# Attention heads turned in 32 by 32 blocks on VectorE instead of by products on TensorE

## The edit

The weighted sum now writes its four groups 128 columns apart, so that bank 6 is a grid of 32 by 32 blocks. VectorE turns all blocks in place of the grid into `heads_q` (two instructions), takes the reciprocal of the sums into the bank, multiplies, and turns the blocks back, in layer 0 into the upper half of the bank and in layer 1 straight into `heads_b`. The heads then lie in another order on the partitions, and the output weights are loaded in that order, by 8 transfers each instead of one. The six products on TensorE and the copy to `heads_t` are gone, and in layer 1 the second copy too; in layer 0 it stays as the copy that makes the high part. VectorE's pieces stand earlier in the step than its normalising did. The bank is set to 1.0 once.

```diff
--- before.py
+++ after.py
@@ -41,6 +41,7 @@
 MASKED = float(2 ** 30)
 EPS = 1e-5
 LARGEST = 3.0e38
+BLOCKS = 16
 
 
 class Step:
@@ -183,10 +184,16 @@
                 sp.dma_start(sin[:, n:n + 1], s.partition_broadcast(P)).then_inc(small_loaded, 16)
             for n in range(3):
                 sp.dma_start(k_in[n][:, :, :], chunked(a[f"L0_ffn_k{n}"])).then_inc(k_loaded, 16)
-            for w in "kvqo":
+            for w in "kvq":
                 for n, name in enumerate((f"L0_xattn_w_{w}", f"L1_xattn_W{w}")):
                     dst = raw[w, n] if w in "kv" else m["w" + w][n]
                     sp.dma_start(dst[:, :, :], chunked(a[name])).then_inc(raw_loaded if w in "kv" else weights_loaded, 16)
+            for n, name in enumerate(("L0_xattn_w_o", "L1_xattn_Wo")):
+                rows = a[name].rearrange("(c n j d) e -> n j d c e", c=KC, n=2, d=DK)
+                for half in range(2):
+                    for j in range(4):
+                        at = QUAD * j + DK * half
+                        sp.dma_start(m["wo"][n][at:at + DK, :, :], rows[half, j]).then_inc(weights_loaded, 16)
             for n, b in enumerate((a["L0_xattn_b_o"], a["L1_xattn_bo"])):
                 sp.dma_start(m["bo"][n][:, :], b.partition_broadcast(S)).then_inc(weights_loaded, 16)
 
@@ -195,7 +202,7 @@
             empty = m["nobody"][:, :].bitcast(F32)
             sp.dma_start(rows, empty.unsqueeze(1).to_broadcast([P, 14, m["nobody"].shape[1]])
                          ).then_inc(m["experts_cleared"], 16)
-            sp.wait_ge(weights_loaded, 96)
+            sp.wait_ge(weights_loaded, 320)
 
         @block.gpsimd
         def _(pool):
@@ -247,7 +254,7 @@
             dve.tensor_scalar(w0_parts[:, :, :], k_in[0][:, :, :], factors[:, 0:1], factors[:, 1:2],
                               ALU.mult, ALU.subtract).then_inc(w_step, 1)
             dve.tensor_scalar(w[2][:, :, :], k_in[2][:, :, :], 2.0, -1.0, ALU.mult, ALU.add)
-            dve.wait_ge(weights_loaded, 96)
+            dve.wait_ge(weights_loaded, 320)
             for n in range(2):
                 dve.tensor_scalar(m["wo"][n][:, :, :], m["wo"][n][:, :, :], m["gate"][:, n:n + 1], None, ALU.mult)
                 dve.tensor_scalar(m["bo"][n][:, :], m["bo"][n][:, :], m["gate"][0:S, n:n + 1], None, ALU.mult)
@@ -530,11 +537,10 @@
         max_parts = sb("max_parts", [S, 2, P], F16)
         max_t = many(2, sb, "max_t", [H // 2, S], F16)
         probs = sb("probs", [CK, UNITS, GT], F32)
-        heads_t = sb("heads_t", [P, GT], F32)
-        inverse = sb("inverse", [S, H], F32)
-        heads_q = sb("heads_q", [S, H, DK], F32)
+        heads_q = sb("heads_q", [P, BLOCKS, QUAD], F32)
+        heads_n = sb("heads_n", [P, BLOCKS, DK], F32)
         if layer:
-            heads_n = sb("heads_n", [P, KC, S], F32)
+            heads_b = sb("heads_b", [P, KC, P], F32)
         else:
             heads_high, heads_low = sb("heads_high", [P, KC, S], F16), sb("heads_low", [P, KC, S], F16)
             wo_high, wo_low = sb("wo_high", [P, KC, D], F16), sb("wo_low", [P, KC, D], F16)
@@ -577,9 +583,9 @@
         rows_scored, rows_maxed = sem("rows_scored"), sem("rows_maxed")
         parts_ready, max_turned, max_ready = sem("parts_ready"), sem("max_turned"), sem("max_ready")
         scored, exped, masked, weighted = sem("scored"), sem("exped"), sem("masked"), sem("weighted")
-        heads_ready, heads_turned, inverted, normed = (sem("heads_ready"), sem("heads_turned"), sem("inverted"),
-                                                       sem("normed"))
-        turned_back, back_high_ready, back_ready = sem("turned_back"), sem("back_high_ready"), sem("back_ready")
+        heads_turned, inverted, normed, turned_back = (sem("heads_turned"), sem("inverted"), sem("normed"),
+                                                       sem("turned_back"))
+        back_high_ready, back_ready = sem("back_high_ready"), sem("back_ready")
         wo_split = sem("wo_split")
         projected, summed = sem("projected"), sem("summed")
         ended = ExitStack()
@@ -589,6 +595,8 @@
         score_bank = m["bank"][3:6]
         head_bank = m["bank"][6]
         work_bank = m["bank"][7]
+        inverse = head_bank[:, 0:BLOCKS]
+        back_bank = head_bank[:, KC * P:2 * KC * P].rearrange("p (c t) -> p c t", c=KC)
         HALF = UNITS // 2
         HH = H // 2
         pool_units = POOL_UNITS
@@ -958,25 +966,10 @@
                     else:
                         pe.wait_ge(exped, UNITS * d.value + i + 1)
                     for j in range(4):
-                        last = pe.matmul(head_bank[QUAD * j:QUAD * (j + 1), t * S:(t + 1) * S],
+                        last = pe.matmul(head_bank[QUAD * j:QUAD * (j + 1), t * P:t * P + S],
                                          values[d.two][:, k, 4 * t + j, :], probs[:, i, j * S:(j + 1) * S],
                                          start=k == 0, stop=k == CH - 1, tile_position=(0, QUAD * j))
                 last.then_inc(weighted, 1)
-
-            def turn_heads(e):
-                pe.wait_ge(heads_ready, e.value + 1)
-                for t in range(NT):
-                    last = pe.transpose(head_bank[0:S, t * P:(t + 1) * P], heads_t[:, t * S:(t + 1) * S], ident[:, :])
-                last.then_inc(heads_turned, 1)
-
-            def turn_heads_back(e):
-
-                pe.wait_ge(normed, e.value + 1)
-                for c in range(KC):
-                    last = pe.transpose(head_bank[:, c * S:(c + 1) * S],
-                                        heads_q[:, :, :].rearrange("q h r -> q (h r)")[:, c * P:(c + 1) * P],
-                                        ident[0:S, 0:S])
-                last.then_inc(turned_back, 1)
 
             def project(e, x):
                 pe.wait_ge(back_ready, e.value + 1)
@@ -989,7 +982,7 @@
                     pe.wait_ge(wo_split, 2)
                 for c in range(KC):
                     if layer:
-                        last = pe.matmul(work_bank[0:S, 0:D], heads_n[:, c, :], m["wo"][layer][:, c, :],
+                        last = pe.matmul(work_bank[0:S, 0:D], heads_b[:, c, 0:S], m["wo"][layer][:, c, :],
                                          start=c == 0, stop=c == KC - 1)
                         continue
                     for n, (part, w) in enumerate(((heads_high, wo_high), (heads_high, wo_low), (heads_low, wo_high))):
@@ -1027,15 +1020,11 @@
                 rows(7, 8)
                 units(5)
                 rows(9)
-                if e.exists(B):
-                    turn_heads(e)
                 units(6, 7)
                 if x.exists(B):
                     make_values(x, p, e, (2,))
                 rows(10)
                 units(8)
-                if e.exists(B):
-                    turn_heads_back(e)
                 units(9)
                 rows(11)
                 if x.exists(B):
@@ -1144,11 +1133,6 @@
                         if d.exists(B):
                             weigh_up(d, e, i)
 
-                if e.exists(B):
-                    act.wait_ge(weighted, e.value + 1)
-
-                    wait(act, heads_turned, e.value)
-                    act.activation(heads_t[:, :], head_bank[:, 0:GT], ACT.Copy).then_inc(heads_ready, 1)
                 if d.exists(B):
                     copy_maxima(d, 1)
                 units(0)
@@ -1169,15 +1153,11 @@
                 if x.exists(B):
                     copy_values(x, e, (2,))
                 units(8)
-                if e.exists(B):
+                if e.exists(B) and not layer:
                     act.wait_ge(turned_back, e.value + 1)
 
                     wait(act, projected, e.value)
-                    turned = head_bank[:, 0:KC * S].rearrange("p (c t) -> p c t", c=KC)
-                    if layer:
-                        act.activation(heads_n[:, :, :], turned, ACT.Copy).then_inc(back_ready, 1)
-                    else:
-                        act.activation(heads_high[:, :, :], turned, ACT.Copy).then_inc(back_high_ready, 1)
+                    act.activation(heads_high[:, :, :], back_bank[:, :, 0:S], ACT.Copy).then_inc(back_high_ready, 1)
                 units(9)
                 if layer:
                     keep_routes(s)
@@ -1194,6 +1174,7 @@
         def _(dve):
 
             dve.memset(max_parts[:, :, HH:], 0.0)
+            dve.memset(head_bank[:, :], 1.0)
             if not layer:
                 dve.tensor_scalar(wo_high[:, :, :], m["wo"][layer][:, :, :], W_SCALE, None, ALU.mult).then_inc(wo_split, 1)
                 dve.wait_ge(wo_split, 1)
@@ -1278,16 +1259,32 @@
                 cols = slice(HH * half, HH * (half + 1))
                 dve.tensor_scalar(max_parts[:, half, 0:HH], row_max[:, cols], -1.0, None, ALU.mult).then_inc(parts_ready, 1)
 
+            def turn_heads(e):
+
+                dve.wait_ge(weighted, e.value + 1)
+                blocks = head_bank[:, :].rearrange("p (c n b q) -> p c n b q", c=KC, n=2, q=QUAD)
```

(40 more changed lines are left out.)

## The computation

```python
# B=32 batch elements, S=112 queries, S2=375 keys, D=256, 16 heads of 16
q, k, v = split_heads(norm(x) @ w_q), split_heads(ctx @ w_k), split_heads(ctx @ w_v)
scores = einsum('bhqd,bhkd->bhqk', q, k) / sqrt(16)
scores = where(mask == 0, -1e9, scores)
attn = softmax(scores, axis=-1)
per_head = einsum('bhqk,bhkd->bhqd', attn, v)
concat = per_head.transpose(0, 2, 1, 3).reshape(b, -1, 256)
x = x + tanh(g) * (concat @ w_o + b_o)
```

## Where the time went without the edit

| | before |
|---|---|
| median of 3 runs | 1668.11 us (1665.64 to 1669.58) |
| the profiled execution: time, span | 1674.53 us, 1672.9 us |
| PE busy in the span | 1477.8 us (88%) |
| DVE busy | 1088.6 us (65%) |
| ACT busy | 816.9 us (49%) |
| POOL busy | 887.9 us (53%) |
| mean granted TensorE clock | 0.956 |

### Profiler output for the unedited kernel

How to read it: one execution, slowest core, us unless ns; L and a number is a source line. 1 busy time by engine, 2 the same in 40 slices (tenths; PEclk the granted TensorE clock), 3 DMA queues, 4 the chain that set the end, 5 groups by cost and what they waited for, 6 DMA issues and landing times. The chain is left out here.

```text
span 1672.9 us, 41172 instructions
## 1 busy us (share of the span) xinstructions
PE 1477.8 (88%) x15371; PEld 1073.3 (64%) x15371; DVE 1088.6 (65%) x3571; ACT 816.9 (49%) x1907; POOL 887.9 (53%) x920
## 2 busy tenths in 40 slices
PE   0689999999999599999993779999999999629997
PEld 0348777777776266666661447777777777417776
DVE  5878777777775355555546757777777777226663
ACT  2346666666665222222221446666667666314441
POOL 1367777777776000000003467778888888723332
PEclk9999999999999699999996989999999999759999
DMA  8775444554541222222215955555565653053540
GB/s 232 217 182 100 103 101 102 107 107 107 107 88 24 57 63 71 63 63 63 62 45 164 237 113 117 115 110 107 124 127 120 118 107 61 20 169 115 154 141 19
DMA packets 221672, 180.02 MB, mean 108 GB/s; under 512 B 70186, under 2 KB 215023, under 8 KB 221480
## 3 DMA queue, kind: packets, MB, share of 16 engines
q1 hardware_dynamic: 215848, 167.69, 43.1%
q0 software_dynamic: 5632, 9.78, 1.9%
HBM read 95.86 MB, written 48.49 MB: 86 GB/s over the span
## 5 line engine op out<-in xcount | busy, mean ns | idle before, releaser
L1098 ACT ACTIVATE probs_a<-bank 125x448 f32<-125x448 f32 x768 | 384.6, 540 | 21.7 <-PE bank L943 12.5
L1270 DVE CUSTOM_DVE_ANT_0 masked_scores_a<-bank,mask_add_a 112x375 bf16<-112x375 f32 x512 | 262.7, 547 | 115.3 <-PE bank L913 111.8
L723 POOL TENSOR_TENSOR probs_a<-probs_a,mask_keep 125x448 int32<-125x448 int32 x256 | 285.2, 1136 | 93.0 <-ACT probs_a L1098 92.8
L723 POOL TENSOR_TENSOR probs_a<-probs_a,keep_a 125x448 int32<-125x448 int32 x256 | 285.8, 1134 | 72.9 <-ACT probs_a L1098 71.1
L1270 DVE CUSTOM_DVE_ANT_0 masked_scores_a<-bank,mask_add 112x375 bf16<-112x375 f32 x512 | 260.8, 549 | 70.6 <-PE bank L913 67.0
L913 PE MATMUL bank<-k_stack_a,q_stack_a 96*128 96x375 f16 x1024 | 291.5, 325 | 5.8 <-DVE row_max_a L1270 4.6
L943 PE MATMUL bank<-q_stack_a,k_stack_a 97*128 97x224 f16 x1536 | 253.0, 259 | 11.3 <-DMA q_stack_a<-max_t_a 10.6
L943 PEld LDWEIGHTS bank<-q_stack_a,k_stack_a 97*128 97x128 f16 x1536 | 146.3, 98 | 71.3 <-DMA q_stack_a<-max_t_a 11.5
L1464 POOL DMA_DIRECT2D x_after_ffn<-y_f x8 | 5.9, 739 | 332.9 <-DVE y_f L1511 332.9
L1625 PE MATMUL bank<-h0h_f,ffn_w 128*128 128x448 f16 x512 | 180.4, 352 | 0.0
L1625 PE MATMUL bank<-h0l_f,ffn_w 128*128 128x448 f16 x512 | 180.4, 352 | 0.0
(11 more groups left out here) (209 smaller groups left out, 3220.1 us busy)
## 6 DMA issues: line engine op xcount, KB each, us to landing
k_stack_a<-k_high_a SPq DMA_DIRECT2D x256, 96.0 KB, 4.1
ctx_in_a<-in_ctx_dram SPq DMA_DIRECT2D x64, 375.0 KB, 3.6
w_in_e<-in_L_ffn_W_dram SPq DMA_DIRECT2D x16, 1024.0 KB
k_stack_a<-k_low_a SPq DMA_DIRECT2D x128, 96.0 KB, 4.3
q_stack_a<-q_split SPq DMA_DIRECT2D x128, 84.0 KB, 3.4
x_and_bias<-xb_a SPq DMA_DIRECT2D x16, 448.0 KB, 4.8
q_split<-high_a SPq DMA_DIRECT2D x32, 224.0 KB, 4.2
x_sum_a<-x_and_bias SPq DMA_DIRECT2D x64, 112.0 KB, 6.2
```

The lines of the kernel that those rows point to most:

```text
L723: pool.tensor_tensor(bits, bits, cols, ALU.mult).then_inc(masked, 1)
L1098: act.activation(probs[:, i, :], score_bank[i % 3][0:CK, 0:GT], ACT.Exp, scale=DK ** -0.5).then_inc(exped, 1)
L1270: dve.tensor_tensor_reduce(masked_scores[:, use_of[x.value, h] % 3, :], bank_of(x, h)[0:S, 0:S2], mask_add[x.four][:, 0:S2], 1.0, -LARGEST ...
```

## A guess before measuring

The prediction took TensorE as the limit. Values 0.7 us later less 0.2 us saved made about 0.5 us a step, 32 us over 64 steps, plus 0 to 2 us setup: 1700 us, 8 times in 10 between 1672 and 1727.

## Measured

The kernel now needs 1.4% more time.

| | before | after |
|---|---|---|
| median | 1665.18 us (6 runs, 1661.28 to 1669.58) | 1690.28 us (6 runs, 1686.83 to 1692.4) |
| ratio to before | | 1.0145, 95% interval 1.0124 to 1.0166 |
| span of the profiled execution | 1672.9 us | 1685.2 us |
| one step of layer 0, mean | 13.20 us | 13.31 us |
| one step of layer 1, mean | 14.32 us | 14.61 us |

What follows compares the result with a forecast made beforehand.

Steps and rivals of the forecast that it cites:

- The products removed lie on the path, 0.63 us a step, 40 us in all: TensorE's removed products: 0.44 us in the first turn, about 0.2 in the turn back; 40 us over 64 steps if nothing else moved.
- a slack of 0.3 us, less than 0.44: Between the second k_low's end and the values' products: 0.3 us spare, less than the 0.44 us TensorE would come earlier.
- `k_low` comes 0.9 to 1.1 us later: VectorE's block turns, reciprocal, product and turn back ahead of the second k_low delay it by 0.9 to 1.1 us.
- the 0.2 us that the prediction took off: Some 0.2 us of VectorE's new work ahead of the second k_low overlaps or falls into gaps.
- A step grows by 0.5 us, 32 us in all: Each step: values start 0.7 us later, TensorE saves 0.2 behind them; about 0.5 us growth, 32 us over 64 steps.
- Setup: 0 to 2 us: At the start, 14 more weight transfers end before VectorE needs them or nearly so, costing 0 to 2 us.
- Strongest way to the other side: the new work falls into VectorE's idle 21%, about 1640 us: VectorE's idle time absorbs its new work, TensorE keeps most of its 40 us; faster by over 0.2% had chance 0.17.

## Review

### Why the prediction came out as it did: the wait for `k_low` was right, its cost and the start were mis-sized

**The main cause.** The change takes six small products from TensorE and puts three block turns on VectorE, ahead of the `k_low` subtraction on which TensorE's products for the values depend (both use one bank). The kernel took 1690.28 us against 1665.18. With `k_low` moved ahead of a single row reduction, and no instruction added or removed, it took 1670.45 us, a ratio of 1.0019 (0.9997 to 1.0042) to the kernel before. So 20 of the 25 us hang on when `k_low` comes; the kernel before had no such time to win, as its values' products waited 1.4 us for `k_low` in the whole execution, against 13.3 us in the changed kernel.

**"The products removed lie on the path, 0.63 us a step, 40 us in all": half held.** TensorE was busy for 100% of the stretch at 300 to 400 us, yet with the products gone and no turn added anywhere the kernel took 1647.33 us, a gain of about 22 us. The steps alone gained 28 us (0.57 us in the mean of layer 0, 0.35 us in that of layer 1), and about 5 us went to a later start, of which below. In a full step of layer 0 the values' products started 0.25 us earlier, not 0.44, since `k_low` still came at 4.78 us of the step; the turn back's 0.19 us came in full. The prediction named this limit (a slack of 0.3 us, less than 0.44) and used it.

**"`k_low` comes 0.9 to 1.1 us later": right in layer 1, too much in layer 0.** It came 0.96 us later in a step of layer 1 and 0.61 us in layer 0. The pieces cost about what was forecast: the turn back took 0.45 us against an estimated 0.4, the first two turns 0.70 us, and the reduction of the maxima's row behind them came only 0.05 us later, as VectorE had waited there before. But in layer 0 VectorE had more to spare ahead of `k_low` than the 0.2 us that the prediction took off: about 0.3 us, by what was added (0.16 + 0.34 + 0.37 + 0.05 us from one start to the next around each piece) less what came out (0.61). Of this one wait of 0.13 us for a row's bank shows in the timeline before; the rest is not resolved.

**"A step grows by 0.5 us, 32 us in all": the term that was mis-sized.** The prediction set one delay of `k_low` for both layers. In one step of each layer the values started 0.36 us later in layer 0 and 0.75 us later in layer 1, less 0.19 us behind them: a full step grew by 0.17 us in layer 0 and by 0.56 us in layer 1, so 0.5 us fits layer 1 alone. Over all steps the mean grew by 0.11 us in layer 0 and 0.30 us in layer 1, 13 us in 62 steps of the profiled pair, not 32. Part of layer 1's steps lost time elsewhere already: after a step of 14.43 us the next one of the kernel before was 14.87 us long, with 0.25 us of waiting for the maxima's transfer. And the last four steps of a layer, in which the pipeline empties, became shorter, by 0.6 us in layer 0 and 1.4 us in layer 1.

**"Setup: 0 to 2 us": too low.** The input's rows are loaded behind the output weights, which now come in 14 more transfers, issued about every 0.47 us. The rows reached VectorE at 40.38 us instead of 37.18, 3.2 us later, the first exponentials came at 119.80 instead of 116.31 us, and the first addition of the output at 143.8 instead of 138.7. The other profiled kernels bear this out: in the five others with 16 transfers the rows came at 39.8 to 41.6 us and the first addition at 142.2 to 146.4; in the one other with the two transfers of before, the kernel before with spare VectorE work added, they came at 35.9 and 133.1 us. VectorE itself stood only 0.86 us for the weights:

```profile
24.86 0.49 DVE L259 TENSOR_SCALAR wo<-wo,gate 128x512 f32<-128x512 f32 x1 [0.86 <-DMA bo<-in_L_xattn_bo_dram]
```

So the sum of 32 us plus 0 to 2 us landed near the measured 25 us with a term that was too large and one that was too small, which is partly luck. The profiled pair shows 13 us in the steps and 5 us up to the first addition of the output. The other 7 us of the 25 between the medians were not settled. The start may hold some of them, as the profiled execution of before began later than the other one with its two transfers, by 138.7 against 133.1 us.

**"Strongest way to the other side: the new work falls into VectorE's idle 21%, about 1640 us": it did not, and in the two places tried it could not be had by moving the work.** With all four pieces behind `k_low` the kernel took 1786.11 us: TensorE waited 1.84 us for the bank of a row that VectorE reduced late, and its granted clock was 0.51 behind the wait. With only the turn back moved there, behind the earlier `k_low`, it took 1687.67 us. In both, a scaling of 8 columns on VectorE had come to lie at the beginning of a GpSimd instruction and took 1.1 us in place of 0.16. A VectorE that idles for 21% was no free VectorE: of its idle time in a step of layer 0, 1.23 and 0.56 us stood at two places early in the step, and between such places each piece delayed something that TensorE needed next. Where the remaining 23 us between 1670.45 us and the 1647.33 us without any turns go is shown in part: in layer 0 two of the row products, which wait for banks that VectorE frees, started 0.14 and 0.41 us later in the step than without turns, and the values 0.24 us later; in layer 1 TensorE waited 0.28 us for the first `k_low`.

### What to carry to other kernels

Before work is moved to an engine with idle time, take one step of the timeline and write down, for each thing the busy engine takes from it, by how much it comes before its use; here that was 0.3 us ahead of the values' products, less than the 0.44 us taken away in front of them, so part of the gain could not come and every delay beyond 0.3 us cost time. Do it for each stage: the same change cost 0.17 us a step in one layer and 0.56 us in the other. The order of the pieces is worth as much as the pieces: one row reduction moved behind `k_low` was worth 20 us, and the same four pieces at another place cost 96 us more. After each move look for the next gate, and for what an instruction now runs beside. Loads split into more transfers are a cost too, for what is loaded behind them.

### What the runs showed of the hardware

A VectorE instruction took several times its shortest duration depending on what GpSimd ran at that time. The product of 128x256 took 0.409 us (median) with its 16-column operand in the bank and 0.786 us, at most 2.911, with that operand in SBUF, and the kernel 1690.28 and 1727.24 us. A scaling of 112x8 from SBUF to SBUF took 0.15 to 0.17 us where GpSimd was idle or, with one exception, within about 0.1 us of the end of a mask. Where it started earlier in one of GpSimd's masks (1.14 us each) it ended 0.02 to 0.04 us behind the mask (122 cases in the eight traces), so it took what was left of the mask, up to some 1.1 us. The changed kernel, then the one with the turn back behind the second `k_low`:

```profile
411.45 1.13 POOL L731 TENSOR_TENSOR probs_a<-probs_a,mask_keep 125x448 int32<-125x448 int32 x1
412.47 0.16 DVE L1260 TENSOR_SCALAR max_parts_a<-row_max_a 112x8 f16<-112x8 f32 x1
...
403.74 1.14 POOL L731 TENSOR_TENSOR probs_a<-probs_a,mask_keep 125x448 int32<-125x448 int32 x1
403.78 1.12 DVE L1260 TENSOR_SCALAR max_parts_a<-row_max_a 112x8 f16<-112x8 f32 x1
```

With both inputs in SBUF the product waited in the same way: it ended 0.28 us behind the mask (0.79 us in all, started 0.63 us into one), in eight cases only behind the second mask after that (2.6 to 2.9 us). It also worked the other way: 19 times the product ran in 0.39 us, and the mask that had started 0.07 or 0.08 us ahead of it took 1.46 us in place of 1.14. The block turns, with one input each, took 0.40 to 0.46 us in all runs, from the bank or from SBUF.

The Trainium skill's page "SBUF — State Buffer", section "Who interferes with whom", says that a VectorE instruction with two SBUF inputs contends with a GpSimd instruction that reads SBUF, and that one with at most one SBUF input does not, unless it runs in a two-port mode, as `tensor_scalar` can; in such a mode whoever issues first has the shared ports for its whole instruction and the other waits. The three kinds of durations above agree with it; that the scaling ran in such a mode is not visible in the trace.

TensorE's granted clock stayed at 1.00 (2.4 GHz) in the full steps of the kernel after (155 to 500 and 1030 to 1395 us), with no wait above 0.3 us. With all four VectorE pieces behind the second `k_low`, TensorE waited 1.84 us; from 0.7 us behind that wait its clock was 0.51 over 3.4 us, near the lower level of 1.2 GHz, and the values' products went from 0.27 to 0.42 us each. With the reciprocals in SBUF it was 0.50 over the 2.9 us behind a wait of 2.55 us. The cost of each of these waits was therefore more than the wait.
